# First contexts' queries loaded and split inside the query stage, the last bank order and store changed, and the key fold ahead of the turns in four rounds

### What is the reference?

```python
x = x + xattn(layernorm(x), ctx, seg_id)   # x 64x32x512, ctx 64x257x512
x = x + self_attn(layernorm(x))
x = x + ffn(layernorm(x))                  # quantised weights and activations

def xattn(q, kv, seg_id):                  # H=16, HD=128, KVC=128, QC=192, R=64
    kv_c = kv @ W_kvc
    q_c = q @ W_dq
    q_nope = heads(q_c @ W_uq); q_rope = rope(heads(q_c @ W_qr))
    k_nope = heads(kv_c @ W_uk); v = heads(kv_c @ W_uv); k_rope = rope(kv_c @ W_kr)
    scores = (q_nope @ k_nope + q_rope @ k_rope) / sqrt(HD + R)
    good = (k_ids <= seg_id) & (k_ids >= seg_id - 8)
    attn = softmax(where(good, scores, NEG))
    return (attn @ v) @ W_o
```

### Which lines change?

The queries of contexts 0 and 1 are loaded, and those of context 0 split, in the query stage's last chunk. The buffers of the split queries share memory with the low latents, of which the last chunk reads another part. In the last group of that chunk the rotary banks are finished before the plain ones. The last plain store is cut in halves; its second half is issued at the start of the key stage. In rounds 2 to 5 of the key stage the fold stands ahead of the turns of the probabilities. On GpSimd the second context's low part comes ahead of the first mask. A body that only moved, such as that of `queries_high`, stays as it was.

```diff
+def load_queries(sp, qs, qn_d, qr_d, n, u):
+    for g in range(2):
+        sp.dma_start(qs.qn_l[:, u, 256 * g:256 * g + 256], qn_d[g, :, bass.ds(n, 1), :].rearrange("p a n -> p (a n)")).then_inc(qs.qn_in[u], 16)
+    for d in range(2):
+        sp.dma_start(qs.qr_l[64 * d:64 * d + 64, u, :].rearrange("r (a n) -> r a n", a=2),
+                     qr_d[:, :, bass.ds(n, 1), :].rearrange("r a b n -> r a (b n)")).then_inc(qs.qr_in[u], 16)
+
+
+def queries_high(act, qs, loads, u):
+    act.wait_ge(qs.qn_in[u], 2 * loads)
+    act.copy(qs.qn[:, u, 0, :], qs.qn_l[:, u, :]).then_inc(qs.qnh_s, 1)
+    act.wait_ge(qs.qr_in[u], 2 * loads)
+    act.copy(qs.qrt[:, u, :], qs.qr_l[:, u, :]).then_inc(qs.qrh_s, 1)
+
+
+def queries_low(pool, qs, m, u):
+    pool.wait_ge(qs.qnh_s, m + 1)
+    pool.tensor_tensor(qs.qn[:, u, 1, :], qs.qn_l[:, u, :], qs.qn[:, u, 0, :].bitcast(F32), ALU.subtract).then_inc(qs.qnl_s, 1)
+    pool.wait_ge(qs.qrh_s, m + 1)
+    pool.tensor_tensor(qs.qrt[0:R, u, :], qs.qr_l[0:R, u, :], qs.qrt[0:R, u, :].bitcast(F32), ALU.subtract).then_inc(qs.qrl_s, 1)
+
+
+def store_plain(sp, qn_d, qn_st, qn_out, c, g, h0, h1):
+    sp.dma_start(qn_d[g, :, bass.ds(16 * c, 16), LQ * h0:LQ * h1],
+                 qn_st[:, g, :, h0:h1].rearrange("p b h q -> p b (h q)")).then_inc(qn_out[g], 16)
+
+
+def store_rotary(sp, qr_d, qr_st, qr_out, c, g):
+    for i in range(4):
+        a, w = i // 2, i % 2
+        half = R // 2
+        sp.dma_start(qr_d[half * a:half * a + half, w, bass.ds(16 * c, 16), 128 * g:128 * g + 128],
+                     qr_st[half * i:half * i + half, g].rearrange("p b j q -> p b (j q)")).then_inc(qr_out[g], 16)
 ...
-    ql = sb("ql", [P, CH, 2, 4 * P], F32R)
+    ql = qs.shared.rearrange("p (c k n) -> p c k n", c=CH, k=2)
 ...
                 def store(c):
-                    for g in range(2):
-                        sp.wait_ge(qn_cp, 16 * c + 8 * (g + 1))
-                        sp.dma_start(qn_d[g, :, bass.ds(16 * c, 16), :], qn_st[:, g].rearrange("p b h q -> p b (h q)")).then_inc(qn_out[g], 16)
-                        sp.wait_ge(qr_sum, 8 * c + 4 * (g + 1))
-                        for i in range(4):
-                            a, w = i // 2, i % 2
-                            sp.dma_start(qr_d[HR * a:HR * a + HR, w, bass.ds(16 * c, 16), 128 * g:128 * g + 128],
-                                         qr_st[HR * i:HR * i + HR, g].rearrange("p b j q -> p b (j q)")).then_inc(qr_out[g], 16)
+                    last = isinstance(c, int) and c == CH - 1
+                    sp.wait_ge(qn_cp, 16 * c + 8)
+                    store_plain(sp, qn_d, qn_st, qn_out, c, 0, 0, 8)
+                    if last:
+                        sp.wait_ge(qn_out[0], 16 * CH)
+                        for g in range(2):
+                            sp.wait_ge(qn_out[g], 16)
+                            sp.wait_ge(qr_out[g], 64)
+                        for u in range(2):
+                            load_queries(sp, qs, qn_d, qr_d, u, u)
+                    sp.wait_ge(qr_sum, 8 * c + 4)
+                    store_rotary(sp, qr_d, qr_st, qr_out, c, 0)
+                    if last:
+                        sp.wait_ge(qn_cp, 16 * c + 12)
+                        store_plain(sp, qn_d, qn_st, qn_out, c, 1, 0, 4)
+                    else:
+                        sp.wait_ge(qn_cp, 16 * c + 16)
+                        store_plain(sp, qn_d, qn_st, qn_out, c, 1, 0, 8)
+                    sp.wait_ge(qr_sum, 8 * c + 8)
+                    store_rotary(sp, qr_d, qr_st, qr_out, c, 1)
                 store(0)
-                with sp.Fori(1, CH) as c:
+                with sp.Fori(1, CH - 1) as c:
                     store(c)
                 sp.wait_ge(k_in, 48)
-                for u in range(2):
-                    sp.wait_ge(qn_out[u], 16 * (CH - u))
-                    sp.wait_ge(qr_out[u], 64 * (CH - u))
+                store(CH - 1)
 ...
+                        if isinstance(c, int) and c == CH - 1 and j == 6:
+                            queries_low(pool, qs, 0, 0)
                         pool.tensor_tensor(qr_st[:, j // 4, :, j % 4, :], rc[:, j % 2, :].rearrange("p (b q) -> p b q", b=16),
                                            rs_[:, j % 2, :].rearrange("p (b q) -> p b q", b=16), ALU.add).then_inc(qr_sum, 1)
 ...
                     for k in range(16):
+                        if isinstance(c, int) and c == CH - 1 and k == 12:
+                            queries_high(act, qs, 16, 0)
                         act.wait_ge(qn_done, 16 * c + k + 1)
 ...
                 for c in range(CH):
                     for i in range(4):
+                        ending = c == CH - 1 and i == 3
                         for j in range(2 * i, 2 * i + 2):
                             rotary_queries(c, j)
+                        if ending:
+                            for j in range(2 * i, 2 * i + 2):
+                                rotary_tail(c, j)
                         for k in range(4 * i, 4 * i + 4):
                             plain_queries(c, k)
                         for k in range(4 * i, 4 * i + 4):
                             plain_tail(c, k)
-                        for j in range(2 * i, 2 * i + 2):
-                            rotary_tail(c, j)
 ...
                             sp.dma_start(cx[:, u, :], ctxT[bass.ds(n, 1), :, :].rearrange("a p n -> (a p) n")).then_inc(cx_in[u], 16)
                             sp.wait_ge(qnl_s, n - 1)
-                        for g in range(2):
-                            sp.dma_start(qn_l[:, u, 256 * g:256 * g + 256], qn_d[g, :, bass.ds(n, 1), :].rearrange("p a n -> p (a n)")).then_inc(qn_in[u], 16)
-                        if not early:
                             sp.wait_ge(qrl_s, n - 1)
-                        for d in range(2):
-                            sp.dma_start(qr_l[64 * d:64 * d + 64, u, :].rearrange("r (a n) -> r a n", a=2),
-                                         qr_d[:, :, bass.ds(n, 1), :].rearrange("r a b n -> r a (b n)")).then_inc(qr_in[u], 16)
-                        if not early:
+                            load_queries(sp, qs, qn_d, qr_d, n, u)
                             sp.wait_ge(wpart_s, n - 1)
                         sp.dma_start(wch[:, u, :, :], Wffn[:, :, bass.ds(n * P, P)]).then_inc(wc_in[u], 16)
 ...
+                store_plain(sp, qn_d, qn_st, qn_out, TILES // 4 - 1, 1, 4, 8)
                 load(0)
+                sp.wait_ge(qn_out[1], 16 * (TILES // 4 + 1))
                 for u in range(2):
-                    sp.wait_ge(qn_out[u], 16 * (TILES // 4))
                     sp.wait_ge(qr_out[u], 64 * (TILES // 4))
 ...
                 pool.tensor_copy(cxs[:, 1, :, :, LK:LK + 1], ident[:, 0:2 * DC].rearrange("p (a c n) -> p a c n", a=2, n=1))
-                queries_low(0, 0)
+                context_low(1, 1)
                 pool.wait_ge(dist_s, 1)
-                pool.wait_ge(qn_out[1], 16 * (TILES // 4))
+                pool.wait_ge(qn_out[1], 16 * (TILES // 4 + 1))
                 window(0)
-                context_low(1, 1)
                 pair(0)
 ...
-                queries_high(0, 16, 0)
                 distance(0, 0, 0)
                 context_high(1, 16, 1)
 ...
                         latent_scores_wait(n)
                         latent_scores(u, 0)
                         latent_scores(u, 2)
+                        filled = not (isinstance(p, int) and t < (1 if j >= 2 else 2))
+                        if not filled:
+                            fold_keys(n)
                         if two:
                             turn_probs(n - 2, u, n + 1)
-                        fold_keys(n)
+                        if filled:
+                            fold_keys(n)
                         if j >= 2:
```

More of the change, by code:

```diff
@@ L189, in build @@
             feed_forward(nc, ctx, f, x_all, wt, wsc, out)
+Queries = namedtuple("Queries", "shared qn qrt qn_l qr_l qn_in qr_in qnh_s qnl_s qrh_s qrl_s")
+def load_queries(sp, qs, qn_d, qr_d, n, u):
[23 more added lines that the diff above has]
+                     qr_st[half * i:half * i + half, g].rearrange("p b j q -> p b (j q)")).then_inc(qr_out[g], 16)
 def cross_attention(nc, ctx, e, x_mid, qn_d, qr_d, ident, wsum, x, ctxT, seg, Wkvc, Wkr2, Wdq, WuqT, WukT, WuvT,
@@ L211, in cross_attention @@
     cxs = area.rearrange("p (u a c n) -> p u a c n", u=2, a=2, c=DC)
+    ql_or_qn = sb("latents_or_queries", [P, 4096], F32R)
+    qn = ql_or_qn[:, 0:2048].rearrange("p (u a n) -> p u a n", u=2, a=2)
+    qrt = ql_or_qn[:, 2048:3072].rearrange("p (u n) -> p u n", u=2)
+    qs = Queries(ql_or_qn, qn, qrt, e.stage[:, 2048:3072].rearrange("p (u n) -> p u n", u=2),
+                 e.stage[:, 3072:4096].rearrange("p (u n) -> p u n", u=2),
+                 [sem("qn_loaded0"), sem("qn_loaded1")], [sem("qr_loaded0"), sem("qr_loaded1")],
+                 sem("queries_high"), sem("queries_low"), sem("rotary_queries_high"), sem("rotary_queries_low"))
```

(22 more changed lines are left out.)

### Where does the old version spend its time?

How to read it: one execution, slowest core, us unless ns; L and a number is a source line. 1 busy time by engine, 2 the same in 40 slices (tenths; PEclk the granted TensorE clock), 3 DMA queues, 4 the chain that set the end, 5 groups by cost and what they waited for, 6 DMA issues and landing times. The chain is left out here.

```text
span 1315.5 us, 25288 instructions
## 1 busy us (share of the span) xinstructions
PE 1250.8 (95%) x8175; PEld 1006.5 (77%) x8194; DVE 935.6 (71%) x2520; ACT 810.6 (62%) x1691; POOL 779.8 (59%) x609
## 2 busy tenths in 40 slices
PE   6999958999999999999999999979999998899998
PEld 5777747899999999999999999767887886444444
DVE  6656646766666666666666666389999998788885
ACT  5633337877777777777777777245545555566665
POOL 5223348878777877877777778134455554344342
PEclk9999989999999999999999999989999999999999
DMA  7527775444444443443444444351211110000000
GB/s 263 201 97 248 232 237 167 139 143 138 134 130 141 142 136 126 147 142 125 142 140 137 130 138 139 104 209 51 72 48 48 48 48 1 9 24 24 21 19 32
DMA packets 109447, 153.76 MB, mean 117 GB/s; under 512 B 8912, under 2 KB 83024, under 8 KB 107344
## 3 DMA queue, kind: packets, MB, share of 16 engines
q1 hardware_dynamic: 109392, 153.05, 36.1%
HBM read 119.46 MB, written 33.55 MB: 116 GB/s over the span
## 5 line engine op out<-in xcount | busy, mean ns | idle before, releaser
L1203 PE MATMUL ps<-wvo,yt 128*128 128x512 f32 x768 | 209.3, 409 | 1.6 <-DVE yt L946 1.6
L878 POOL TENSOR_TENSOR stage<-stage,rinv 128x1024 f32<-128x1024 f32 x64 | 121.3, 1895 | 121.0 <-ACT stage L1054 113.6
L1203 PEld LDWEIGHTS ps<-wvo,yt 128*128 128x128 f32 x768 | 144.2, 188 | 34.5 <-DVE yt L946 2.0
L1046 ACT ACTIVATE stage<-stage,nb 128x257 f32<-128x257 f32 x256 | 127.5, 500 | 54.0 <-DVE nb L960 54.0
L1650 PE MATMUL s_ps<-self_wqkv,s_xnt 128*128 128x512 f32 x576 | 143.8, 404 | 3.1 <-ACT s_xnt L1564 1.8
L861 POOL TENSOR_TENSOR queries_or_context<-cx,queries_or_context 128x1028 fp32r<-128x1028 f32 x63 | 138.1, 2193 | 0.1
L1650 PEld LDWEIGHTS s_ps<-self_wqkv,s_xnt 128*128 128x128 f32 x576 | 107.2, 190 | 30.1 <-ACT self_wqkv L1621 1.8
L1157 PE MATMUL ps<-kvt,qn 128*128 128x256 f32 x768 | 128.4, 289 | 0.9 <-POOL qn L872 0.9
L937 DVE TENSOR_TENSOR pt<-ps,pt 128x512 fp32r<-128x512 f32 x128 | 88.3, 691 | 54.9 <-ACT pt L1073 52.9
L960 DVE CUSTOM_DVE_ANT_0 stage<-ps,stage 128x256 f32<-128x256 f32 x256 | 109.8, 480 | 8.8 <-issue 8.7
L1134 PE MATMUL ps<-queries_or_context,wkvc 128*128 128x258 f32 x768 | 104.3, 286 | 10.6 <-PEq L319 10.6
(11 more groups left out here) (226 smaller groups left out, 3174.0 us busy)
## 6 DMA issues: line engine op xcount, KB each, us to landing
cx<-in_ctxT SPq DMA_DIRECT2D x64, 514.0 KB, 4.2
qn_d<-stage SPq DMA_DIRECT2D x8, 2048.0 KB, 6.4
stage<-qn_d SPq DMA_DIRECT2D x128, 128.0 KB, 2.3
stage<-qr_d SPq DMA_DIRECT2D x128, 128.0 KB, 2.7
stage<-in_Wffn SPq DMA_DIRECT2D x64, 192.0 KB, 2.8
stage<-in_Wffn SPq DMA_DIRECT2D x16, 768.0 KB, 4.7
qr_d<-ln_buf SPq DMA_DIRECT2D x32, 256.0 KB, 4.6
ln_buf<-in_x SPq DMA_DIRECT2D x16, 256.0 KB, 6.0
```

What stands on the lines that cost most here:

```text
L878: pool.tensor_tensor(pr[:, u, :, 0:LM], pr[:, u, :, 0:LM], rinv[:, u, :].rearrange("p (a b) -> p a b", b=1).to_broadcast([P, 4, LM]), ALU. ...
L1046: last = act.activation(pr[:, u, g, :], pr[:, u, g, :], ACT.Exp, bias=nb[:, u, g:g + 1], scale=-1.0, accum_out=rsum[:, u, g:g + 1])
L1203: last = pe.matmul(CB, yt[:, ty, b, k, :], wvo[:, a, head(k), :], start=(k + i == 0), stop=(k == H - 1 and i == 2))
```

### What were the times without the change?

| what | value |
|---|---|
| median of 3 runs (lowest to highest) | 1317.64 us (1316.18 to 1318.53) |
| profiled execution: its own time, and its span in the trace | 1317.35 us, 1315.5 us |
| busy in the span: TensorE, VectorE, ScalarE, GpSimd | 95%, 71%, 62%, 59% |
| 160 to 180 us: TensorE busy, granted clock | 18.12 of 20 us, 1.00 |
| 180 to 200 us | 7.25 of 20 us, 0.63 |
| 200 to 210 us | 7.96 of 10 us, 0.88 |
| 210 to 220 us | 8.20 of 10 us, 1.00 |
| last chunk: first plain store issued, its four rotary stores issued | 167.55 us, 170.48 to 175.68 us |
| last chunk: second plain store issued; last GpSimd sum ends | 179.94 us, 183.72 us |
| plain store of 2048 KB, median from issue to landing | 6.4 us |
| one context's plain and rotary query loads, median to landing | 2.3 us, 2.7 us |
| issuing two plain and two rotary query loads (from 188.65 and from 192.50) | 1.85 + 1.26 us, 1.09 + 1.19 us |
| GpSimd, low part of plain and of rotary queries | 1.30 us, 1.28 us |

### Faster or slower?

Run time went up by 0.59%.

The changed kernel took 1325.01 us (median of 4, 1324.09 to 1326.04) against 1317.05 us for the kernel before (median of 4). The ratio is 1.0059, 95% interval 1.0042 to 1.0077: it is slower by 8.0 us. The profiled execution has a span of 1324.2 us against 1315.5 us.

A forecast was written before the change was run, and what follows sets the result against it. The prediction held that no throughput sets the time: SyncE's rotary stores end the query stage, then short dependence chains set every context round. Terms 0 - 1.8 + 3.8 = plus 2.0 us on 1317.64 gave 1319.6 us, range 1314.8 to 1322.5.

The forecast's parts named there:

- The fold: Key stage, rounds 2 to 5: fold ahead of the turns moves all by about 1.0 us a round, plus 3.8 us.
- The first rounds: Key stage's first round: key copy no longer waits behind the context's high copy, fold starts sooner; minus 1.8 us kept.
- The stage's end: End of the query stage: SyncE issues its last rotary stores at 187.6 to 188.9 us against 187.88; counted 0.
- the sum: Over the whole kernel: 0 - 1.8 + 3.8 = plus 2.0 us, from 1317.64 to 1319.6 us.

### Why was the prediction wrong?

**The outcome and its main cause.** The change made the kernel slower by 8.0 us; 2.0 us were forecast (1319.6 us, range 1314.8 to 1322.5). The main cause is the fold ahead of the turns in rounds 2 to 5. With this order alone put into the kernel before, the time rose from 1319.05 to 1324.97 us. With this order alone taken out of the changed kernel, it was 1319.34 us, no longer different from the kernel before (ratio 1.0003, 0.9994 to 1.0013). In the traces the four rounds grew from 34.05 to 38.49 us. Set against the forecast in these times, the fold cost 5.9 us (interval 3.7 to 8.0) where 3.8 were counted, and everything else 0.3 us (interval -0.8 to 1.7) where a gain of 1.8 was counted. The traces show where.

**The fold, right in mechanism, 0.6 us too small.** The prediction said that fold first makes TensorE wait for the shifted keys, and that the turns, the first probability copy, its low part and the low rotary key all move by 1.0 us in four rounds, 3.8 us in all (four times 1.0 is 4.0). It was 4.44 us, 1.02 us in round 2 and 1.12 to 1.15 us in the others (8.41, 8.56, 8.54 and 8.54 us before, 9.43, 9.68, 9.69 and 9.69 after). That the orders on ScalarE and VectorE make most of it is shown by one run: with the rotary key ahead of the probabilities there too, fold to scores fell from 3.07 to 1.72 us and the four rounds to 35.02 us.

**The first rounds, right.** The prediction said that without the first context's split in the key stage the key copy no longer waits, for 1.8 us. From the key stage's start to the end of round 1 it took 21.66 us before and 19.62 after, 2.04 us less.

**The stage's end, the step that failed.** The prediction counted 0 for the end of the query stage: a half store issued in 0.35 us, four rotary stores issued behind it in 3.9, and GpSimd's last sums no later than before. From the start of the query chunks to the key stage it took 119.45 us instead of 116.88, 2.57 more. Counted from the start of the chunks, the last four rotary stores began 0.54 us later, behind GpSimd's last sums; they then took 6.27 us to issue instead of 3.89; TensorE started 0.45 us behind them instead of 0.80. The half store itself took 1.27 us to issue, but that lay in SyncE's wait for GpSimd. With the plain store whole and at the start of the key stage, the last four rotary stores took 3.07 us and chunks to key stage 116.28 us; in the pair with the turns first it fell from 118.79 to 116.31. So in the traces the half store in that place costs 2.5 to 3.2 us. The device times do not confirm the size: in that pair they are 1319.34 and 1318.86 us, with intervals that overlap.

The prediction read the half store as a smaller store. It is also one of other packets, 512-byte runs instead of 16 KB, 3984 more over the kernel; it was still in the queue while the rotary stores were issued (issued at 183.55 us, landed 7.3 us later); and it stands 2.76 us ahead of them, where the whole store of before stood 4.05 us ahead. How much is due to the packets and how much to the place is open. Behind a whole store that stood 2.93 us ahead, four rotary stores of the kernel before took 5.20 us, so large packets too can go with a slow issue. No run had a half store in large packets.

The Trainium skill, page "DMA: Bandwidth & Descriptors", section "Why small descriptors are slow (HBM only)", names a cost of small packets: every packet pays a fixed overhead on the engine's internal bus, and every operation carries descriptor metadata. The trace agrees in direction: 1 MB in 512-byte runs landed after 7.3 us, 2 MB in 16 KB packets after 6.4; the half store shared the queue with rotary stores from both sides, so not all of that need be the packets.

**What the sum left out.** Two stretches of unchanged code ran partly at half clock (1.2 of 2.4 GHz) in the changed kernel's profile: 1.78 us lost ahead of the query chunks, and about 1.95 us after 842 us. The first is not the change's: the kernel before with only the fold moved had it at the same place, with its chunks starting at 73.67 us instead of 71.80. About 2 us after round 5 were lost in all four traces that have the fold ahead and the old orders elsewhere, and in none of the three with the turns first (1073.1 to 1073.2 us against 1071.1 to 1071.2). But the place differs: three lost 1.5 us of it in the last output product (13.0 us instead of 11.46), while with the fold alone that product took 11.46 us and the clock fell at 1140 to 1148 us (granted 0.56 and 0.59). It may belong to the fold order through the times at which later work falls; no run settles that. The trace's sum is 1.78 + 2.57 - 2.04 + 4.44 + 1.95 = 8.70 us, the difference of the spans. Measured once more beside the kernel before, the changed kernel was 5.5 us over it (ratio 1.0042, 1.0027 to 1.0056), close to the 5.0 us of the three changed stretches.

### What carries over to other kernels?

When a producer is moved ahead in one engine's order, look at its consumers' orders on the other engines too: here fold came ahead of the turns, while ScalarE and VectorE still did the turned probabilities first, so the earlier fold waited for the later turns. Before a transfer is cut, work out the contiguous run of the piece, and ask which transfers stand behind it and how closely. Halved by heads, the runs became 512 bytes; halved by contexts they would have stayed at 8 KB, but every bank would have had to be ready first, and that was not run. When two traces differ, cut them at marks first and check the granted clock of the stretches that did not change.

### What was not expected of the hardware?

How long a DMA takes to issue differed with what stood in the queue ahead of it. In the kernel before, a rotary store of 256 KB took 0.32 to 1.72 us to issue; behind the half store it took 0.80 to 2.23 us in the four traces that have it. Four together took 3.07 us with no plain store ahead, 3.89 and 5.20 behind a whole store in the last chunk of the kernel before, and 5.60 to 6.27 behind the half store.

A half-clock stretch came or stayed away in identical code. After 2.60 us of idle at about 33 us, the granted clock from 34 to 38 us was 1.00 in four of the eight traces and 0.57 to 0.68 in the other four:

```profile
34.00:38.00 4.00, 4.00 (x27) 3.47 (x25) 1.86 (x7) 2.46 (x6) 1.61 (x3) 1.00 0.99 379
```

```profile
34.00:38.00 4.00, 4.00 (x17) 3.15 (x16) 1.93 (x6) 0.80 (x2) 1.55 (x2) 0.68 0.98 373
```

The first is the changed kernel with the turns first, the second the changed kernel again; up to there their code is the same. From the end of that idle to the start of the chunks it took 38.4 to 39.2 us in the four traces at full clock and 40.0 to 40.1 in the other four, so the half clock cost 0.8 to 1.6 us. The Trainium skill, page "TensorE: Matmul & The Clock Gate", section "Part 1: The HAM clock gate (the "warmup" mystery)", says that how many matmuls run cold at a kernel's start varies from run to run of one kernel; these traces show the like in mid-kernel.
